# Expert layers on parts of the TensorE array: second layer in quarters, third layer in column halves

**Profiler page.** The page is one execution under the profiler, slowest core; times in us unless marked ns, Lnnn a source line. Parts: engine busy times, 40 slices in busy tenths (PEclk is TensorE's granted clock), DMA queues, the critical chain, the costliest instruction groups (busy, mean ns, idle before and its releaser), DMA issues.

```text
span 406.1 us, 9479 instructions
## 1 busy us (share of the span) xinstructions
PE 355.6 (88%) x2678; PEld 285.0 (70%) x2678; DVE 296.2 (73%) x1158; ACT 279.5 (69%) x583; POOL 160.4 (39%) x165
## 2 busy tenths in 40 slices
PE   0436787999999999999999999999999999999994
PEld 0324575767878787868687878787877787777564
DVE  5445466678787888889797978887888886757540
ACT  1355446597787878787878787879696967646540
POOL 0040425161717172635354453536271718062100
PEclk9999555699999999999999999999999999999998
DMA  5112101000110102020202020202020000000000
GB/s 124 45 34 43 24 16 38 2 1 2 30 30 24 36 19 42 6 51 2 54 0 57 0 57 0 57 0 57 0 52 5 19 0 21 2 19 2 19 21 21
DMA packets 29437, 10.44 MB, mean 26 GB/s; under 512 B 24814, under 2 KB 29286, under 8 KB 29414
## 3 DMA queue, kind: packets, MB, share of 16 engines
q1 hardware_dynamic: 28866, 9.86, 10.4%
q10 hardware_dynamic: 548, 0.30, 0.3%
HBM read 7.09 MB, written 3.07 MB: 25 GB/s over the span
## 4 chain that ended last, share of the span: by engine, by line
PE 77%; DVE 7%; ACT 6%; issue 4%; DMA 2%; POOL 1%; SPq 0%; POOLq 0%; ACTq 0%; DVEq 0%
PE bt L486 16%; PE bh L401 11%; PE bt L537 6%; PE bs L578 5%; PE bs L632 5%; PE bh L379 4%; PE bh L380 4%; PE bx L653 4%; PE bl L371 4%; PE bx L424 3%; PE bk L417 3%; ACT e L685 2%; DVE kk L1105 2%; DMA x_in<-x_dram 2%; PE bk L455 2%
## 5 line engine op out<-in xcount | busy, mean ns | idle before, releaser
L685 ACT ACTIVATE e<-bh,cols 128x375 f32<-128x375 f32 x192 | 101.0, 571 | 5.3 <-PE bh L380 2.2
L401 PE MATMUL bh<-e,w 128*128 128x375 f32 x192 | 74.7, 485 | 0.1
L486 PE MATMUL bt<-w,e2g 128*125 128x64 f32 x576 | 72.6, 277 | 0.0
L486 PEld LDWEIGHTS bt<-w,e2g 128*125 128x125 f32 x576 | 69.1, 189 | 0.6
L917 DVE TENSOR_TENSOR e2g<-e,bk 128x375 f32<-128x375 f32 x96 | 51.8, 542 | 6.6 <-PE bk L417 4.7
L326 POOL TENSOR_TENSOR bn<-bn,minus_half 128x1 f32<-128x1 f32 x16 | 8.9, 558 | 85.7 <-DVE bn L1126 85.7
L905 DVE SCALAR_TENSOR_TENSOR y<-xT,cols,y 128x375 f32<-128x375 f32 x64 | 38.9, 607 | 4.6 <-ACT y L774 2.9
L379 PE MATMUL bh<-l,stack_hi 128*128 128x375 f16 x96 | 31.7, 331 | 8.7 <-ACT e L685 8.6
L336 POOL TENSOR_TENSOR kn<-kn,minus_half 64x2 f32<-64x2 f32 x16 | 11.1, 697 | 69.2 <-DVE kn L1228 69.2
L401 PEld LDWEIGHTS bh<-e,w 128*128 128x128 f32 x192 | 32.5, 190 | 6.3 <-issue 0.7
L424 PE MATMUL bx<-const_in,x_in 125*128 125x125 f32 x96 | 18.8, 312 | 17.9 <-DMA x_in<-x_dram 10.4
(11 more groups left out here) (159 smaller groups left out, 886.2 us busy)
## 6 DMA issues: line engine op xcount, KB each, us to landing
x_in<-x_dram SPq DMA_DIRECT2D x32, 187.5 KB
out_dram<-y_out SPq DMA_DIRECT2D x32, 93.8 KB
stack<-stack_dram SPq DMA_DIRECT2D x1, 336.0 KB
const_in<-squares_const SPq DMA_DIRECT2D x1, 192.0 KB, 2.4
w<-w_dram ACTq DMA_DIRECT2D x1, 192.0 KB
w<-w_dram SPq DMA_DIRECT2D x1, 96.0 KB
head<-head_dram ACTq DMA_DIRECT2D x1, 48.2 KB
pick_in<-pick_const ACTq DMA_DIRECT2D x1, 36.0 KB
```

Source lines behind the costliest of these rows:

```text
L401: nc.tensor.matmul(bh[i % 2][:, 0:T], w2[:, j, :], e1[:, j, b * NT:(b + 1) * NT, :], start=True, stop=True).then_inc(E2P.sem, 1)
L486: i = nc.tensor.matmul(dst, e2g[:, j, g, :], w3[:, j, :], start=False, stop=j == J - 1)
L685: nc.scalar.activation(dst[:, j, b * NT:(b + 1) * NT, :], bh[i % 2][:, 0:T].rearrange("p (j t) -> p j t", j=NT), ACT.Relu, bias=bias[:, j: ...
```

**Starting point.**

| what | value |
|---|---|
| time, median of 3 runs | 407.31 us (407.22 to 407.48) |
| time of the profiled execution | 407.97 us |
| span in its profile | 406.1 us |
| TensorE (PE) busy | 355.6 us, 88% |
| VectorE (DVE) busy | 296.2 us, 73% |
| ScalarE (ACT) busy | 279.5 us, 69% |
| GpSimd (POOL) busy | 160.4 us, 39% |
| second layer, line 401 | 192 instructions |
| third layer, line 486 | 576 instructions |

**Computes.**

```python
h1 = relu(einsum('bsd,edh->bseh', features, expert_w1) + expert_b1)   # E=6, D=H=64
h2 = relu(einsum('bseh,ehf->bsef', h1, expert_w2) + expert_b2)
expert_out = einsum('bsef,efo->bseo', h2, expert_w3) + expert_b3
sel = take_along_axis(expert_out, top_i[:, :, :, None], axis=2)       # top 2 of 6
combined = sum(sel * routing_weights[..., None], axis=2)
...
h = h + combined
```

**Modification.** The second layer becomes, for each `j`, four products of 64x64 blocks, each with its own 64 rows and 64 columns of the array, so the zero blocks drop out. For the second sequence the two experts come out in exchanged halves of the partitions; its biases, gate-spreading matrix and third-layer weights are stored in exchanged order for that. The third layer takes the weights as the stationary operand and streams 375 tokens; the two sequences use the two column halves of the array. Its result has channels on partitions: ScalarE copies it, last in its step, and in the following step (a sixth stage, O) TensorE first of all turns it back with three transposes and VectorE, also first of all, adds it to the residual, in place of GpSimd. The program has one step more at the end. All third-layer products now stand at the end of the step; before, half of them stood ahead of the centring products `h`, `centre_f`. GpSimd's copy of the residual moves to the end of its step.

```diff
-            def expert2(n, i):
-                j, b = i // 2, i % 2
...
-                nc.tensor.matmul(bh[i % 2][:, 0:T], w2[:, j, :], e1[:, j, b * NT:(b + 1) * NT, :],
-                                 start=True, stop=True).then_inc(E2P.sem, 1)
+            def expert2(n, j):
+
+                if j == 0:
+                    pe.wait_ge(E1A.sem, E1A.at(2 * J, n))
+                else:
+                    pe.wait_ge(E2A.sem, E2A.at(2 * j, n))
+                pe.sem_inc(carrier)
+                for b, low in ((0, 0), (0, 1), (1, 1), (1, 0)):
+                    rows, cols_ = (bass.ds(C * low, C), bass.ds(C * (low ^ b), C))
+                    i = nc.tensor.matmul(bh[b][cols_, 0:T], w2[rows, j, C * low:C * (low + 1)],
+                                         e1[rows, j, b * NT:(b + 1) * NT, :],
+                                         start=True, stop=True)
+                i.then_inc(E2P.sem, 1)
...
-            def third_layers(n, slot, B_, half):
...
+            def third_layers(n, slot, B_):
+
+                pe.wait_ge(GA.sem, GA.at(2 * J, n))
...
-                for g in range(half * NT, (half + 1) * NT):
-                    dst = bt[0:TP, g * C:(g + 1) * C]
-                    nc.tensor.matmul(dst, gateT[:, slot, g, :], b3_parts[:, :],
+                for b in range(2):
+                    nc.tensor.matmul(bt[b * C:(b + 1) * C, 0:T], b3_parts[:, :],
+                                     gateT[:, slot, b * NT:(b + 1) * NT, :],
                                      start=True, stop=False)
-                    for j in range(J):
-                        i = nc.tensor.matmul(dst, e2g[:, j, g, :], w3[:, j, :],
+                for j in range(J):
+                    for b in range(2):
+                        i = nc.tensor.matmul(bt[b * C:(b + 1) * C, 0:T], w3[:, b, j, :],
+                                             e2g[:, j, b * NT:(b + 1) * NT, :],
                                              start=False, stop=j == J - 1)
                 i.then_inc(EO.sem, 1)
 
+            def turn_out(o):
+
+                pe.wait_ge(EO.sem, EO.at("copy", o))
+                for j in range(NT):
+                    i = nc.tensor.transpose(bt[0:TP, j * 128:(j + 1) * 128], e_out[:, j, :], ident)
+                i.then_inc(EO.sem, 1)
...
+                if O:
+                    turn_out(o)
                 if F:
                     pe.wait_ge(x_ready[slot], loaded(f, slot))
...
                 if N:
                     expert2(n, 0)
-                    expert2(n, 1)
...
-                if N:
-                    expert2(n, 2)
...
                 if N:
-                    expert2(n, 3)
+                    expert2(n, 1)
...
                     spread(n, slot, A, M, 1)
-                    expert2(n, 4)
...
                     spread(n, slot, A, M, 2)
-                    expert2(n, 5)
+                    expert2(n, 2)
...
                     expert1(m, 3, N)
-                if N:
-                    third_layers(n, slot, B_, 0)
...
                     expert1(m, 5, N)
                 if N:
-                    third_layers(n, slot, B_, 1)
+                    third_layers(n, slot, B_)
...
-                    act.wait_ge(EO.sem, EO.at("product1", n))
-                    nc.scalar.activation(e_out[:, :, :], bt[0:TP, 0:G * C].rearrange(
-                        "p (g c) -> p g c", g=G), ACT.Copy).then_inc(EO.sem, 1)
+                    act.wait_ge(EO.sem, EO.at("product", n))
+                    nc.scalar.activation(e_out[:, :, :], bt[:, 0:T].rearrange(
+                        "p (j t) -> p j t", j=NT), ACT.Copy).then_inc(EO.sem, 1)
...
+                if O:
+
+                    dve.wait_ge(YR.sem, YR.at(1, o))
+                    dve.wait_ge(EO.sem, EO.at("turn", o))
+                    V.tensor_tensor(
+                        y_out[:, 1 - slot, :, :].rearrange("p (b j) c -> p b j c", b=2),
+                        bt[0:TP, 0:NT * 128].rearrange("p (j b c) -> p b j c", j=NT, b=2),
+                        y_out[:, 1 - slot, :, :].rearrange("p (b j) c -> p b j c", b=2),
+                        ALU.add).then_inc(YS.sem, 1)
```

More of the change, by code:

```diff
@@ L90, in audio_tower @@
         pick_in = sb("pick_in", [4 * E, J, 128])
-        pick = sb("pick", [128, J, 128], F16)
+        pick = sb("pick", [128, 2, J, 128], F16)
         rank_in = sb("rank_in", [128, E + 2])
@@ L106, in audio_tower @@
         w2 = sb("w2", [128, J, 128])
-        w3 = sb("w3", [128, J, C])
+        w3 = sb("w3", [128, 2, J, C])
         b3 = sb("b3", [4 * E, C])
@@ L117, in audio_tower @@
         b1 = cols[:, TAPS + 6:TAPS + 6 + J]
-        b2 = cols[:, TAPS + 6 + J:TAPS + 6 + 2 * J]
+        B2 = TAPS + 6 + J
+        b2 = sb("b2", [128, 2, J])
         br1 = cols[0:RH, TAPS + 6 + 2 * J:]
@@ L165, in audio_tower @@
         e2g = sb("e2g", [128, J, G, TP])
-        e_out = sb("e_out", [TP, G, C])
+        e_out = sb("e_out", [128, NT, TP])
         y_out = sb("y_out", [TP, 2, G, C])
@@ L208, in audio_tower @@
         E1P, E1A = Count(sem("expert1_product"), 2 * J), Count(sem("expert1_relu"), 2 * J)
-        E2P, E2A = Count(sem("expert2_product"), 2 * J), Count(sem("expert2_relu"), 2 * J)
+        E2P, E2A = Count(sem("expert2_product"), J), Count(sem("expert2_relu"), 2 * J)
         GP, GA = Count(sem("gates_spread"), 2 * J), Count(sem("gated"), 2 * J)
-        EO = Chain(sem("experts_out"), "product0 product1 copy")
+        EO = Chain(sem("experts_out"), "product copy turn")
         YS = Count(sem("residual_added"), 1)
@@ L217, in audio_tower @@
             (pick_in[:, :, :], const["pick"]), (b3[:, :], w["b3"]), (rank_in[:, :], const["rank"]),
-            (wr2_in[:, :], w["wr2"]), (w2[:, :, :], w["w2"]), (w3[:, :, :], w["w3"]),
+            (wr2_in[:, :], w["wr2"]), (w2[:, :, :], w["w2"]), (w3[:, 0, :, :], w["w3"]),
+            (w3[0:C, 1, :, :], w["w3"][C:2 * C]), (w3[C:2 * C, 1, :, :], w["w3"][0:C]),
+            (b2[:, 0, :], w["cols"][:, B2:B2 + J]),
+            (b2[0:C, 1, :], w["cols"][C:2 * C, B2:B2 + J]),
+            (b2[C:2 * C, 1, :], w["cols"][0:C, B2:B2 + J]),
         ]
@@ L230, in peeled @@
             def peeled(s):
-                run(s, s % 2, [s == 0] + [0 <= s - stage < PAIRS for stage in range(5)])
+                run(s, s % 2, [s == 0] + [0 <= s - stage < PAIRS for stage in range(6)])
             first = 6
@@ L237, in steps @@
                 for parity in range(2):
-                    run(2 * half + parity, parity, [False] + [True] * 5)
-            for s in range(PAIRS, PAIRS + 4):
+                    run(2 * half + parity, parity, [False] + [True] * 6)
+            for s in range(PAIRS, PAIRS + 5):
                 peeled(s)
@@ L296, in step @@
             def step(s, slot, at_work):
-                S, F, A, B_, M, N = at_work
-                f, a, b, m, n = s, s - 1, s - 2, s - 3, s - 4
+                S, F, A, B_, M, N, O = at_work
+                f, a, b, m, n, o = s, s - 1, s - 2, s - 3, s - 4, s - 5
                 if M:
@@ L313, in step @@
                                             ALU.add).then_inc(AT.sem, 1)
[L314 to L323, removed]
                 if F:
@@ L351, in step @@
                                             ALU.pow).then_inc(L1.sem, 1)
-                if N:
[L354 to L360, removed]
+                if M:
+                    pool.wait_ge(AT.sem, AT.at("h2", m))
+                    if worked(m - 2):
+                        pool.wait_ge(stored[1 - slot], 16 * (m - 2 - (1 - slot)) + 32)
+                    pool.sem_inc(carrier)
+                    nc.gpsimd.tensor_copy(y_out[:, 1 - slot, :, :], h2[:, 1 - slot, :, :]
+                                          ).then_inc(YR.sem, 1)
             steps(pool, step)
@@ L416, in spread @@
                     pe.wait_ge(RT.sem, RT.at("copy", n))
-                nc.tensor.matmul(bk[i % 2][:, 0:T], pick[:, j, :],
+                nc.tensor.matmul(bk[i % 2][:, 0:T], pick[:, b, j, :],
                                  gateT[:, slot, b * NT:(b + 1) * NT, :],
@@ L470, in queries @@
                 split_product(bx[:, 0:T], l1, Q0, 128, h_).then_inc(QC.sem, 1)
-            def third_layers(n, slot, B_, half):
[L474 to L480, removed]
-                for g in range(half * NT, (half + 1) * NT):
-                    dst = bt[0:TP, g * C:(g + 1) * C]
-                    nc.tensor.matmul(dst, gateT[:, slot, g, :], b3_parts[:, :],
+            def third_layers(n, slot, B_):
+                pe.wait_ge(GA.sem, GA.at(2 * J, n))
+                if B_:
+                    pe.wait_ge(AT.sem, AT.at("scaled", n + 2))
+                elif worked(n - 1):
+                    pe.wait_ge(YS.sem, YS.at(1, n - 1))
+                for b in range(2):
+                    nc.tensor.matmul(bt[b * C:(b + 1) * C, 0:T], b3_parts[:, :],
+                                     gateT[:, slot, b * NT:(b + 1) * NT, :],
                                      start=True, stop=False)
-                    for j in range(J):
```

(45 more changed lines are left out.)

3 lines of the change are left out of this document (removed).

**Outcome.** Change in run time: +3.6%.

The kernel after takes 422.69 us (median of 4 runs, 420.72 to 427.48), the kernel before 407.39 us in the same comparison: ratio 1.0358, 95% interval 1.031 to 1.0406. It is slower by about 15 us. The traced execution is the longest of the four (427.48 us, span 425.3 us) and counts as a slow one; the trace of a fast run of the same kernel with idle-time products added shows the same steps, and one low stretch of the clock behind the loop in place of two.

The account below looks back on a forecast made before the run. TensorE was taken to bound the kernel: a third-layer gain, second-layer loss and later VectorE chain gave steps of 21.3 to 22.1 us, adding 3 to 16 us over 16 steps, plus some 1.5. Predicted 415 us, range 395 to 440.

Parts of the forecast that it names:

- TensorE bounds the kernel where the change acts: Loop step: TensorE said to be the limit, busy 20.5 of 21.1 us, with VectorE at 18.0 and ScalarE at 17.0.
- a net gain of 0.8 us a step: Third layer: saving forecast from its new form, after the turn back and TensorE's wait for ScalarE's copy.
- Quarters overlap only as a staircase, 1.6 us a set, 1.0 us lost a step: Second layer: four products take five pass times, 1.6 us for each pair now taking 1.27; 1.0 us lost over three.
- Third layer 2.4 us, turn about 0.8 us of waiting: Third layer: 2.4 us in place of 4.3; TensorE idles about 0.8 us at step start for ScalarE's copy.
- That TensorE would wait for VectorE's activation h: Before the centring products: without the first half of the third layer as filler, TensorE waits until VectorE's activation ends.
- VectorE gets the addition, 0.55 us, first in its step and behind the turn: Step head: the residual addition, 0.55 us, moves VectorE's chain to the last gating back by over 1 us.
- The added step, 1.5 us: End of the program: the one extra step was forecast to add some 1.5 us.
- The forecast step of 21.3 to 22.1 us: Loop: step length forecast after the change, from 21.1 us; 16 steps add 3 to 16 us.

Follow-up runs that it names:

- third layer divided: Kernel after with the third layer's bias products and its j=0 and j=1 products moved ahead of the centring products; 434.28 us, ratio 1.0658.

**Why the range held, and which steps of the argument did not.**

**Main cause.** Two costs add up to the 15 us. The first, 6.7 us, is the third layer's new form: alone it took 414.15 us against 407.48, with steps of 21.8 to 21.9 us in place of 21.1, because at the head of the step TensorE's turn waits for ScalarE's copy, and VectorE's addition, ahead of all its other work, for the turn. With only the turn and the addition moved later in the step the time was 407.76 us against 407.70 (about 0.3 us a step are left there, made up by a shorter part behind the loop). The second, 8.5 us, came with the second layer in quarters, and came at the lower clock: at full clock the steps are 0.1 us shorter with the quarters than without. TensorE's granted clock fell to 0.50 for 3.4 us in five of eleven traced steps, which lasted 0.6 to 0.9 us longer for it, and in the last steps behind the loop for 13.7 and 10.2 us. With 0.64 us of whole-array products, whose results nobody reads, put ahead of the third quartered set, the loop had no such fall and the time was 418.28 us.

More of the second cost lies behind the loop than in it. From the copy that ends the eleventh step to its end the kernel after takes 77.0 us in its trace, which is of the longest run, and the third layer alone 67.7; the eleven steps together are only 2.5 us longer than with the third layer alone. With products nobody reads at TensorE's waits in the loop (423.08 us), the part behind it is 73.3 us, with one low stretch in place of two, and the eleven steps are 3.8 us longer. The last step shows the price: 14.17 us at a clock of 0.64 in the kernel after, 10.59 at full clock with the same instructions in that run. Of the 4.1 us by which 418.28 us exceeds 414.15, part are the added products themselves: two steps behind the loop take 17.35 and 11.37 us with them and 16.72 and 10.59 without, all at full clock.

**TensorE bounds the kernel where the change acts: half right.** TensorE was busy 20.5 of 21.1 us a step. Yet the second layer alone in quarters left the step at 21.0 to 21.3 us at full clock, with TensorE busy 19.8. That change does two things: it saves TensorE work, and it gathers six products at three places of the step, since four at once need both sequences. With the third layer in its new form the two were told apart: whole products gathered at the three places made the step 22.5 us in place of 21.85, and quarters in their stead brought it back to 21.7 to 21.8. So the quarters do shorten the step, by 0.7 us, and the gathering takes that back: a product that had filled a wait of TensorE for VectorE, 0.65 us a step, no longer stands there. For the third layer the price in TensorE time failed outright: a net gain of 0.8 us a step was forecast, and alone it cost 0.7.

That goes with a step in which the engines wait for each other: VectorE works 17.9 us in it and waits for 3 to 4. In the kernel after, VectorE's waits over the eleven steps are led by these (total us, times, longest us):

```profile
DVE at L1063 <- PE bt L545: 11.8, 11, 1.1
DVE y_out L1029 <- PE bt L494: 7.7, 10, 0.8
DVE rs L941 <- ACT rt L807: 7.1, 11, 0.6
DVE ks L1088 <- ACT k_sq L737: 5.0, 11, 0.5
```

In the kernel before, three of the four are there, the last of them shorter; the second, the wait for the turn, is new:

```profile
DVE at L1049 <- PE bt L537: 10.5, 11, 1.0
DVE rs L936 <- ACT rt L804: 7.1, 11, 0.6
DVE ks L1074 <- ACT k_sq L734: 2.9, 10, 0.3
```

It is 0.7 to 0.8 us a step, where VectorE began the step shown before with 0.36 us of idleness; the step grew by 0.6 to 0.7. Which chain of waits sets the step as a whole was not shown: the one put forward before these runs, through VectorE's work up to h, asked for 20.3 us with the quarters alone, and that did not come.

**Quarters overlap only as a staircase, 1.6 us a set, 1.0 us lost a step: wrong.** The argument was that each f32 product is two passes in its own quarter and that products started in order overlap only in part. A set of four took 0.80 us to the start of the next product, against 1.27 for two whole ones, so 1.4 us of TensorE's time a step were saved (three sets). In the trace eight passes take 0.86 us; in order and one pass at a time in each quarter, four products would need at least five passes of 0.32 us. The Trainium skill says as much of what overlaps: "TensorEngine Tiling (Array Packing)", section "Tiling Modes", "Key Properties", has tiles load weights and multiply in parallel, and the trace agrees (0.86 us for eight passes). The same list of the Trainium skill says that a change of the tiling mode drains TensorE. Here a set takes 0.80 us where two passes of 0.32 would be 0.64, so the changes into quarters and back cost an estimated 0.16 us a set at most, if a pass in a quarter is as long as one on the whole array.

**Third layer 2.4 us, turn about 0.8 us of waiting: right in size.** It took 2.35 us, and TensorE idled 0.65 us for the copy. Of the forecast 0.8, 0.39 were a misreading: that was ScalarE's idle time ahead of its copy, spent waiting for the product, and not a delay behind it (the copy at 295.70 began 0.04 us after the last product's end at 295.66). That TensorE would wait for VectorE's activation h without the first half of the third layer ahead of it was right as well (1.2 us a step in the mean). But this wait does not set the step: with two thirds of the third layer put in front of it, the step stayed at 21.6 to 21.7 us, and the wait reappeared at the copy (1.95 us).

**VectorE gets the addition, 0.55 us, first in its step and behind the turn: right in its place, offset as work.** That VectorE's chain moves back because the addition waits for the turn at the head of the step is the first of the two causes, as the 6.7 us show that went when both were moved later. As work it cost nothing: the addition takes 0.56 us, but VectorE's busy time stayed at 17.9 us a step. Its scaling of the first layer norm ran beside GpSimd's addition before, and no longer does; groups of the two kernels in the loop (busy us, mean ns, idle before):

```profile
L1030 DVE TENSOR_TENSOR t<-hc,ln 125x384 f32<-125x384 f32 x11 | 14.0, 1275 | 1.8 <-POOL ln L350 1.8
```
```profile
L1044 DVE TENSOR_TENSOR t<-hc,ln 125x384 f32<-125x384 f32 x10 | 5.5, 550 | 0.0
```

**The added step, 1.5 us: not to be seen.** From the end of the eleventh step to the end the third layer alone, which has the step, takes 67.7 us, the kernel before 68.1.

**The clock was not in the argument at all.** The forecast step of 21.3 to 22.1 us held 21.7 at full clock; the sum then gives 412 to 425 us, and the forecast of 415 is where the kernel is without the quarters (414.15), and short of the 422.7 measured by about the 8.5 us that came with them at the lower clock. That the forecast came so near is in part luck, errors that cancel: a loss of 1.0 us a step at the quarters that did not come, a gain of 0.8 at the third layer that was a loss, and a loss at the clock that was not foreseen.

**What stays open.** What makes the clock fall. At the third quartered set it may be that a quartered product keeps the clock up less than a whole one of the same length, or that there was just less work in that stretch: with whole products in pairs at the same three places the clock stayed up there, but each place then held 1.27 us of TensorE work in place of 0.80. And falls came without quarters too: with the third layer alone and its turn moved later, in two of eleven steps of the longest run, behind waits of 1.5 and 1.7 us for h; and in the kernel after with its third layer divided, in four of eleven behind waits of 1.8 to 2.0 us. The third layer alone had waits for h of up to 1.7 us and no fall.

**To carry to other kernels.**

When TensorE is 97% busy but other engines wait on it and it on them, don't price saved TensorE time as saved step time. When a form that saves work also forces another order, test the order alone: here the order cost 0.65 us a step, and the quarters gave back 0.7. A result that must be copied by one engine and read by two others belongs behind work that doesn't need it, not at the head of everyone's queue: that reordering alone was worth 6.4 us here (414.15 to 407.76). After thinning TensorE's work, compare the granted clock step by step, and in the steps behind the loop too; filling idle time elsewhere in the step didn't help here, work just ahead of the fall did.

**What the runs showed of the hardware that was not expected.**

- Four f32 products of 64x64 blocks in four quarters run at the same time, both passes of each: eight passes in 0.86 us, the next product 0.80 us after the first, where four passes of whole products took 1.27.
- TensorE's granted clock fell to 0.50 in a step in which TensorE idled 1.0 us in all (with idle-time products at its waits), and stayed at 1.00 in steps in which it idled 2.7 us (third layer alone). What stood right ahead of the fall were router products of six columns and a quartered set; with 0.64 us of whole products there it did not fall in eleven steps. In other variants it fell 0 to 1.7 us after TensorE had resumed from a wait of 1.5 to 2.0 us, without quarters as well (third layer alone, turned later: twice in eleven steps).
- A VectorE instruction with two inputs in SBUF took 1275 ns on average in the kernel before, where GpSimd's addition runs at the same time, and 550 ns in the kernel after, where it does not. In the trace of the kernel before it matters which began first: of the eleven, the one that began 0.20 us ahead of GpSimd's addition took 0.56 us, and the ten that began 0.07 to 0.19 us behind it took 1.27 to 1.36. The Trainium skill, "GPSIMD Engine Reference", section "Specifications", says that GpSimd shares its SBUF interfaces with VectorE and contends with instructions of two SBUF inputs; the two traces agree.

```profile
127.16 0.56 DVE L1030 TENSOR_TENSOR t<-hc,ln 125x384 f32<-125x384 f32 x1
127.36 1.21 POOL L359 TENSOR_TENSOR y_out<-y_out,e_out 125x384 f32<-125x384 f32 x1 [0.24 <-ACT e_out L865]
...
296.31 1.08 POOL L359 TENSOR_TENSOR y_out<-y_out,e_out 125x384 f32<-125x384 f32 x1
296.45 1.36 DVE L1030 TENSOR_TENSOR t<-hc,ln 125x384 f32<-125x384 f32 x1
```
